# Attention of a fused vision-and-text layer: products of one tile shape, sides copied in two parts, another order on three engines

## The diff under test

The key and query tiles get 128 rows: the keys of image 0 lie in rows 0 to 63 and those of image 1 in rows 64 to 127, with zeros in the query tile where the other image's rows are, so that the scores are three products of 128 x 128 weights with 176 columns in place of two and three smaller ones. The probabilities of the third chunk are turned in three full transposes. The attention goes to three banks (one a chunk): sides first, rests last, with a zero-padded tile for the third chunk's sides. ScalarE copies the sides in two parts, writes the keys in three and normalises h1 later in its step. VectorE writes the queries in two parts, adds the embedding bias ahead of the maxima, takes the reciprocal before the statistics, and normalises the first chunk ahead of the split of the hidden layer. GpSimd splits both halves of x in one step and does the shifts and logits one step later.

```diff
...
         xnT_lo = sb("xnT_lo", [D, 2 * TOK], f32r)
         hid_hi, hid_lo = [p.rearrange("p (m n) -> p m n", m=2) for p in part[4:6]]
-        kT = sb("kT", [DA, 2 * TOK])
-        qT = sb("qT", [DA, WIDE])
+        kT = sb("kT", [128, SIDE + TOK])
+        qT = sb("qT", [128, WIDE])
         emb = sb("emb", [128, 3, XD])
...
-        side_T = sb("side_T", [SIDE, 3, 128])
+        side_T = sb("side_T", [SIDE, 2, 128])
+        side_2 = sb("side_2", [SIDE, 3, REST])
         rest_T = sb("rest_T", [128, 3, 128])
...
+        def attended(c):
+            return (B[7], B[5], B[4])[c][:, 0:XD]
         def chunk(rows, c):
...
             return rows[:, STARTS[c]:STARTS[c] + 128]
-        UP = [B[2], B[3], B[4], B[6]]
+        UP = [B[2], B[3], B[6], B[4]]
         REST_AT = (0, 2, 1)
...
                 pe.wait_ge(s_xnl, t + 1)
                 for m in range(4):
+                    if m == 3:
+                        wait(pe, s_h2, t)
                     product(pe, UP[m][:, 0:2 * TOK], wup_hi[:, m, :], wup_lo[:, m, :], xnT_hi[:],
...
                 for m in range(2):
                     last = pe.matmul(B[4][:, m * TOK:(m + 1) * TOK], chunk(qT, m),
-                                     kT[:, m * TOK:(m + 1) * TOK], start=True, stop=True)
+                                     kT[:, m * SIDE:m * SIDE + TOK], start=True, stop=True)
                 last.then_inc(s_sc, 1)
-                for m, at, key, n in ((0, 0, 0, TOK), (1, 0, STARTS[1], SIDE), (1, SIDE, TOK, REST)):
-                    first = SIDE + m * REST
-                    last = pe.matmul(B[5][m * REST:(m + 1) * REST, at:at + n], qT[:, first:first + REST],
-                                     kT[:, key:key + n], start=True, stop=True)
-                last.then_inc(s_sc, 1)
+                pe.matmul(B[5][:, 0:TOK], chunk(qT, 2), kT[:, 0:TOK], start=True, stop=True).then_inc(s_sc, 1)
...
-                flat = prob[:].rearrange("p c k -> p (c k)")
-                for c in range(3):
+                for c in range(2):
                     pe.wait_ge(s_exp, 3 * t + 1 + c)
-                    at = c * TOK + (REST if c == 1 else 0)
-                    pe.transpose(B[2][0:SIDE, c * 128:(c + 1) * 128], flat[:, at:at + SIDE], ident_s[:])
-                    if c == 1:
-                        pe.transpose(B[3][:, REST:REST + 128], flat[:, SIDE:SIDE + 2 * REST], ident_s[:])
-                for m, to in ((0, 128 + REST), (1, 0)):
-                    last = pe.matmul(B[3][m * REST:(m + 1) * REST, to:to + REST], prob[:, 2, SIDE:TOK],
-                                     ident_s[:, m * REST:(m + 1) * REST], start=True, stop=True)
+                    at = c * (TOK + REST)
+                    last = pe.transpose(B[2][0:SIDE, c * 128:(c + 1) * 128], prob_flat[:, at:at + SIDE], ident_s[:])
                 last.then_inc(s_ta, 1)
+                pe.transpose(B[3][:, 128:256], prob_flat[:, SIDE:SIDE + 2 * REST], ident_s[:])
+                pe.wait_ge(s_exp, 3 * t + 3)
+                at = 2 * TOK + SIDE
+                pe.transpose(B[4][0:SIDE, 384:512], prob[:, 2, 0:SIDE], ident_s[:]).then_inc(s_t2, 1)
+                pe.transpose(B[3][:, 256:384], prob_flat[:, at:at + 128], ident_s[:])
+                pe.transpose(B[3][:, 0:128], prob_flat[:, at - REST:at - REST + 128], ident_s[:]).then_inc(s_tr, 1)
...
                 pe.wait_ge(s_emb, t + 1)
                 pe.wait_ge(s_pa, t + 1)
+                for m in range(2):
+                    pe.matmul(attended(m), side_T[:, m, :], emb[0:SIDE, m, :], start=True, stop=False)
+                pe.wait_ge(s_p2, t + 1)
+                sides = side_2[:].rearrange("p k q -> p (k q)")
+                for m in range(2):
+                    pe.matmul(attended(2), sides[:, m * REST:m * REST + 128], emb[0:SIDE, m, :],
+                              start=(m == 0), stop=False)
                 pe.wait_ge(s_pd, t + 1)
-                for m in range(2):
-                    to = B[7][:, m * XD:(m + 1) * XD]
-                    pe.matmul(to, side_T[:, m, :], emb[0:SIDE, m, :], start=True, stop=False)
-                    pe.matmul(to, rest_T[:, REST_AT[m], :], emb[:, 2, :], start=False, stop=True)
-                for m in range(2):
-                    pe.matmul(B[7][m * REST:(m + 1) * REST, 2 * XD:3 * XD], side_T[:, 2, m * REST:(m + 1) * REST],
-                              emb[0:SIDE, m, :], start=True, stop=False)
-                pe.matmul(B[7][:, 2 * XD:3 * XD], rest_T[:, REST_AT[2], :], emb[:, 2, :], start=False,
-                          stop=True).then_inc(s_o, 1)
+                for c, done in ((2, s_o2), (0, None), (1, s_o)):
+                    last = pe.matmul(attended(c), rest_T[:, REST_AT[c], :], emb[:, 2, :], start=False, stop=True)
+                    if done is not None:
+                        last.then_inc(done, 1)
...
                 act.wait_ge(s_kq, t + 1)
                 wait(act, s_sc, 2 * t)
-                act.activation(kT[:], B[2][0:DA, 0:2 * TOK], ACT.Identity,
-                               bias=bkq_s[0:DA, :]).then_inc(s_k, 1)
+                for m, to, first, n in ((0, 0, 0, TOK), (1, SIDE, TOK, TOK), (1, 0, STARTS[1], SIDE)):
+                    last = act.activation(kT[m * DA:(m + 1) * DA, to:to + n], B[2][0:DA, first:first + n],
+                                          ACT.Identity, bias=bkq_s[0:DA, :])
+                last.then_inc(s_k, 1)
...
             def exps(t):
-                wait(act, s_ta, t)
+                wait(act, s_tr, t)
                 wait(act, s_ri, t)
...
                 act.wait_ge(s_ta, t + 1)
                 wait(act, s_o, t)
-                act.copy(side_T[:], B[2][0:SIDE, 0:384].rearrange("p (c q) -> p c q", c=3)).then_inc(s_pa, 1)
+                act.copy(side_T[:], B[2][0:SIDE, 0:256].rearrange("p (c q) -> p c q", c=2)).then_inc(s_pa, 1)
+                act.wait_ge(s_t2, t + 1)
+                act.copy(side_2[:, 0:3:2, :], B[4][0:SIDE, 384:512].rearrange("p (k q) -> p k q", k=2)
+                         ).then_inc(s_p2, 1)
...
                 if there(t):
                     keep_k(t)
-                if there(t - 1):
-                    normalise_h1(t - 1, 1 - par)
                 if there(t + 3):
...
                 if there(t + 1):
                     keep_xnT(t + 1)
+                if there(t - 1):
+                    normalise_h1(t - 1, 1 - par)
                 if there(t + 4):
...
             dve.memset(eps_s[:], EPS)
             dve.memset(rest_T[:], 0.0)
+            dve.memset(side_2[:], 0.0)
             dve.memset(hid[:, 2:4, 2 * TOK:WIDE], 0.0)
             dve.memset(hT[:, :, 2 * TOK:WIDE], 0.0)
-            dve.memset(qT[:, 2 * TOK:WIDE], 0.0)
+            dve.memset(qT[:], 0.0)
+            dve.memset(kT[:], 0.0)
+            dve.memset(prob_flat[:, 3 * TOK:], 0.0)
             dve.memset(minus_s[:], -1.0).then_inc(s_const, 1)
...
                 dve.wait_ge(s_kq, t + 1)
                 wait(dve, s_sc, 2 * t)
-                dve.tensor_scalar(qT[:, 0:2 * TOK], B[2][DA:2 * DA, 0:2 * TOK], bkq_s[DA:2 * DA, :], None,
-                                  ALU.add).then_inc(s_q, 1)
+                for m in range(2):
+                    last = dve.tensor_scalar(qT[m * DA:(m + 1) * DA, m * TOK:(m + 1) * TOK],
+                                             B[2][DA:2 * DA, m * TOK:(m + 1) * TOK], bkq_s[DA:2 * DA, :], None,
+                                             ALU.add)
+                last.then_inc(s_q, 1)
...
                 stats(turned(par), st1, s_st1)
-            def normalise_h0(t, par):
-                wait(dve, s_t1, t)
-                dve.wait_ge(s_r1[1], t + 1)
-                for c in range(3):
-                    last = dve.tensor_scalar(xn[:, c, :], turned(par)[:, c, 0:D], mv1[:, c, 0:1],
-                                             rs1[:, 1, c:c + 1], ALU.subtract, ALU.mult)
-                last.then_inc(s_xn, 1)
+            def normalise_h0(t, par, c):
+                if c == 0:
+                    wait(dve, s_t1, t)
+                    dve.wait_ge(s_r1[1], t + 1)
+                last = dve.tensor_scalar(xn[:, c, :], turned(par)[:, c, 0:D], mv1[:, c, 0:1],
+                                         rs1[:, 1, c:c + 1], ALU.subtract, ALU.mult)
+                if c == 2:
+                    last.then_inc(s_xn, 1)
...
                 dve.tensor_tensor(h0[:, par], turned(par), pos_s[:], ALU.add).then_inc(s_h0, 1)
+            def invert(t):
+                dve.wait_ge(s_exp, 3 * t + 3)
+                dve.reciprocal(rinv[:], rsum[:]).then_inc(s_ri, 1)
             def keep_rest_T(t):
-                dve.wait_ge(s_ta, t + 1)
+                dve.wait_ge(s_tr, t + 1)
                 wait(dve, s_o, t)
                 flat = rest_T[:].rearrange("p c q -> p (c q)")
-                dve.tensor_copy(flat[0:REST, 0:192], B[3][0:REST, REST:REST + 192])
-                dve.tensor_copy(flat[REST:128, 192:384], B[3][REST:128, 0:192]).then_inc(s_pd, 1)
```

(43 more changed lines are left out.)

## The program it belongs to

```python
h = concatenate([cls, patches @ W.T + b], 1) + pos_emb
h = concatenate([h, txt], axis=1)                      # (128, 176, 128)
n = layernorm(h)
embs = relu(n @ We1 + be1) @ We2 + be2                 # (128, 176, 128)
kq = relu(n @ Wk1 + bk1) @ Wk2 + bk2                   # (128, 176, 2 * 64)
K, Q = kq[..., :64], kq[..., 64:]
h = h + softmax(Q @ K.T) @ embs                        # per image
h = h + ffn(layernorm(h))                              # 8 experts, top 1024 tokens each, gelu
```

## The kernel as it stood

| what | before |
|---|---|
| time, median of 3 (lowest to highest) | 1143.61 us (1143.6 to 1145.24) |
| profiled execution: time / span | 1146.22 us / 1144.3 us |
| busy share of the span: TensorE, its weight loads | 85%, 75% |
| busy share: VectorE, ScalarE, GpSimd | 58%, 59%, 58% |
| granted TensorE clock, mean over the span | 0.918 of full speed |
| DMA traffic over the span | 99.34 MB, mean 87 GB/s |
| chain of work that ended last: TensorE, GpSimd, issue, VectorE, DMA | 62%, 15%, 10%, 9%, 2% |

### One profiled run, no edit

How to read it: one execution, slowest core, us unless ns; L and a number is a source line. 1 busy time by engine, 2 the same in 40 slices (tenths; PEclk the granted TensorE clock), 3 DMA queues, 4 the chain that set the end, 5 groups by cost and what they waited for, 6 DMA issues and landing times.

```text
span 1144.3 us, 25504 instructions
## 1 busy us (share of the span) xinstructions
PE 968.0 (85%) x7192; PEld 859.5 (75%) x7192; DVE 668.9 (58%) x2291; ACT 675.0 (59%) x1513; POOL 668.8 (58%) x772
## 2 busy tenths in 40 slices
PE   4999999999999999999999999999854549986750
PEld 3888888888888888888888888888733348876640
DVE  4566666666666666666666666666636684431110
ACT  2567766776677667667766776677535515543310
POOL 4566566655666566656566656665210057888775
PEclk8999999999999999999999999999965559998885
DMA  6233333333333333333333333334611012232332
GB/s 195 72 112 95 105 92 109 95 105 97 105 94 104 106 98 97 100 109 95 100 96 111 95 105 91 109 96 126 197 36 25 1 36 47 40 42 40 40 30 25
DMA packets 108509, 99.34 MB, mean 87 GB/s; under 512 B 35263, under 2 KB 90047, under 8 KB 108223
## 3 DMA queue, kind: packets, MB, share of 16 engines
q1 hardware_dynamic: 96063, 90.36, 27.8%
q0 software_dynamic: 11264, 8.40, 5.4%
q10 hardware_dynamic: 1152, 0.20, 0.1%
HBM read 70.92 MB, written 27.98 MB: 86 GB/s over the span
## 4 chain that ended last, share of the span: by engine, by line
PE 62%; POOL 15%; issue 10%; DVE 9%; DMA 2%; SPq 1%; ACT 0%; DVEq 0%; POOLq 0%; ACTq 0%
PE bank L387 12%; PE bank L389 10%; PE bank L388 9%; POOL out L1510 9%; PE bank L578 8%; POOL xs L1500 5%; PE bank L588 4%; PE bank L543 4%; PE bank L621 4%; DVE st L1090 3%; PE bank L622 3%; PE bank L595 2%; PE bank L626 2%; PE bank L624 2%; DVE rest_T L1132 2%
## 5 line engine op out<-in xcount | busy, mean ns | idle before, releaser
L1440 POOL TENSOR_TENSOR parts<-xs,parts 128x858 fp32r<-128x858 f32 x128 | 260.2, 2033 | 293.6 <-ACT parts L843 293.6
L860 ACT ACTIVATE shared<-bank,bup_s 128x352 f32<-128x352 f32 x256 | 134.1, 549 | 105.9 <-PE bank L389 105.9
L387 PE MATMUL bank<-parts 128*128 128x286 f32 (+1 forms) x448 | 148.7, 332 | 14.5 <-POOL parts L1440 11.4
L389 PE MATMUL bank<-parts 128*128 128x286 f32 (+1 forms) x448 | 140.6, 314 | 0.0
L388 PE MATMUL bank<-parts 128*128 128x286 f32 (+1 forms) x448 | 140.2, 313 | 0.0
L1510 POOL DMA_INDIRECT out<-lg_y,row x64 | 104.5, 1633 | 25.9 <-issue 18.6
L843 ACT CAST parts<-xs 128x858 fp32r<-128x858 f32 x128 | 115.4, 902 | 5.3 <-PE bank L389 5.1
L1500 POOL DMA_INDIRECT xs<-xm_dram,row x64 | 63.9, 999 | 92.6 <-DVE row L1365 73.4
L1452 POOL TENSOR_TENSOR rs<-rs,half_s 128x3 f32<-128x3 f32 x128 | 109.4, 855 | 10.0
L1143 DVE SCALAR_TENSOR_TENSOR h<-bank,rinv,shared 128x136 f32<-128x136 f32 x192 | 57.1, 353 | 87.0 <-PE bank L626 87.0
L387 PEld LDWEIGHTS bank<-parts 128*128 128x128 f32 x448 | 86.3, 193 | 21.4 <-issue 12.6
(11 more groups left out here) (205 smaller groups left out, 2396.1 us busy)
## 6 DMA issues: line engine op xcount, KB each, us to landing
xs<-in_x SPq DMA_DIRECT2D x128, 429.0 KB, 3.3
w_s<-in_w SPq DMA_DIRECT2D x2, 2048.0 KB
out<-h SPq DMA_DIRECT2D x64, 56.0 KB
xm_dram<-xm SPq DMA_DIRECT2D x64, 56.0 KB
out<-h SPq DMA_DIRECT2D x64, 55.5 KB
xm_dram<-xm SPq DMA_DIRECT2D x64, 55.5 KB
shared<-in_txt SPq DMA_DIRECT2D x64, 32.0 KB, 2.9
out<-h SPq DMA_DIRECT2D x64, 32.0 KB
```

The costliest lines, as they stand in the source:

```text
L387: pe.matmul(to, w_lo, x_hi, start=start, stop=False)
L389: return pe.matmul(to, w_hi, x_lo, start=False, stop=stop)
L860: act.activation(hid[:, m, 0:2 * TOK], UP[m][:, 0:2 * TOK], ACT.Relu, bias=bup_s[:, m:m + 1]).then_inc(s_ra, 1)
L1440: pool.tensor_tensor(xs_lo[:, part, :], xs[:, par, part, :], xs_hi[:, part, :].bitcast(f32), ALU.subtract).then_inc(s_xl, 1)
```

## On the chip

The changed kernel takes 1050.26 us (median of 4 runs, 1049.87 to 1050.75) against 1143.85 us before (median of 4, 1143.6 to 1145.24).

A forecast was written before the change was run, and what follows sets the result against it. TensorE was taken to bound the loop over 64 pairs. Savings of about 1.0 us less 0.3 to 0.4 returned gave 0.65 us a pair net, times 62 pairs 40 us: 1104 us, 8 times in 10 between 1080 and 1132.

The forecast's parts named there:

- the part given back on ScalarE: Loop over pairs: keys in three instructions and normalisation and rounding ahead of the relus return 0.3 to 0.4 us a pair.
- Its sum: Loop over pairs: savings on TensorE of about 1.0 us, 0.65 us a pair net, times 62 pairs 40 us.
- TensorE bounds the loop: Loop over 64 pairs: TensorE busy 48.49 of 50.00 us at clock 1.00, the other engines with 30% and more to spare.
- The scores save 0.35 us a pair: Scores on TensorE: three products of one shape take about 0.9 us in place of 1.25, saving 0.35.
- The wait ahead of the attention goes: 0.45: Ahead of the attention on TensorE: sides first and rests last remove the 0.47 us wait for the rests' copy, saving 0.45.
- The attention and the turned probabilities save 0.1 each: TensorE: attention with seven products of one shape saves about 0.1 us; turned probabilities without four narrow products, another 0.1.
- The chain counted as some 3 us: First relu through both casts and VectorE's split to the keys' second half: some 3 us, about as long as TensorE's work beside it.
- Search and experts stay as they are: Outside the loop over pairs: the search and the experts were forecast to stay unchanged.
- It could be slower if ScalarE delayed the relus: Loop: ScalarE delays relus, then keys, by over 1 us; pair grows 0.3 us, about 1163 us; chance of slower 0.07.

## Review

### Why the prediction was wrong

The prediction had the direction, the place and the kinds of saving on TensorE; what it had wrong was the part given back on ScalarE, which did not come, and the size of the savings. Its sum was less than half of the gain. The main cause of the measured outcome: TensorE sets the pair, and its pair became 1.49 us shorter (12.64 to 11.15 us), 0.69 of it by not standing idle ahead of the attention and 0.69 by products of one tile shape (scores 0.40, attention 0.15, turned probabilities 0.14), while the new orders of GpSimd, ScalarE and VectorE kept every other chain behind it (VectorE's share was not measured alone). With the attention made to wait for the rests again the kernel took 1093.6 us in place of 1050.3; with the scores of before, 1073.9; with the old orders of all three engines, 1115.9.

Step by step:

- **TensorE bounds the loop, 48.49 of 50 us busy.** Right, but by little: GpSimd's chain to the keys held them back by 0.12 us. After the change it is busy 50.00 of 50.
- **The scores save 0.35 us a pair.** Right: 0.40, and with the scores of before put back the kernel took 23.7 us more. Half of it was the 0.20 us of issue idle on the first weight load of 64 columns (508.52), gone now that the scores keep one shape. By the Trainium skill's page "TensorEngine Tiling (Array Packing)", section "Tiling Modes", changing the tiling mode drains TensorE; this trace agrees in that three of the changes, in the scores, the turned probabilities and the attention, had 0.17 to 0.20 us of idle ahead of the weight load, and the changed kernel has none there.
- **The wait ahead of the attention goes: 0.45.** Right in kind, too small: 0.69. The 0.47 us on the first matmul of the attention was counted; that stage, from the first turned row to the attention, was 0.99 us long and became 0.30. The weight load of the attention showed 0.66 us of idle where its matmul showed 0.47, and the stage shrank by about the former. With the attention alone made to wait again, the idle was 0.80 us on the weight load and 0.60 us on the matmul, and the stage grew by 0.77 us. Read the gap from start to start, not from the wait alone.
- **The attention and the turned probabilities save 0.1 each.** Near: 0.15 and 0.14, though no working stood behind them, and the four narrow products that were counted in each are two, shown as two instructions each. Neither part was put back alone.
- **Nothing was counted ahead of the keys.** 0.13 us were there: GpSimd's split of the hidden layer left TensorE's weight load idle for 0.19 us before. With the new orders of the three other engines alone the kernel took 12.6 us less (1132.9 against 1145.6).
- **0.3 to 0.4 us a pair are given back on ScalarE, because normalising h1 and rounding x ahead of the relus makes the chain from the relus to the keys too long.** This is the step that failed. Half of its reasoning came true: the first relu starts 1.00 us behind the start of the up product, where it was 0.77. But the chain behind it got shorter at two other engines. GpSimd subtracts 0.08 us after the first rounding ends (503.82 to 503.90), where it came 0.48 us after (503.69 to 504.17), held by its split of x and its root; and VectorE's subtraction for the second half takes 0.55 us in place of 0.81. The chain counted as some 3 us, from the first relu to the end of that subtraction, takes 2.62 us (502.75 to 505.37) in place of 2.89 (502.61 to 505.50), and the second half of the keys starts at 505.49. The keys wait for nothing, and nothing is given back. Moving the normalisation of h1 was not a cost: with that move alone undone, and GpSimd's shifts coming late as in the changed kernel, the kernel took 1120.2 us, 70 us more. The chain of before, on ScalarE, GpSimd and TensorE:

```profile
503.20 0.49 ACT L865 CAST parts<-shared 128x352 fp32r<-128x352 f32 x1
...
504.17 0.95 POOL L1445 TENSOR_TENSOR parts<-shared,parts 128x352 fp32r<-128x352 f32 x1
...
505.17 0.19 PEld L387 LDWEIGHTS bank<-parts,wkq_lo 128*128 128x128 f32 x1 [0.19 <-POOL parts L1445]
```

- **Search and experts stay as they are.** Right: from the first count to the end 286.3 us before and 285.8 us after.
- **It could be slower if ScalarE delayed the relus.** The danger was real and lay elsewhere: with GpSimd's order alone put back the kernel took 1199.2 us, slower than before. The prediction looked for the next chain on ScalarE and VectorE and left out GpSimd, whose chain to the keys (rounded hidden layer, split of x, root, subtraction) ended at 505.12: the keys started at 505.17, where they could have started at 505.05, 0.13 us behind the last matmul of the projection (504.92). This chain, 0.12 us behind TensorE, was the next bound. With the old orders of all three engines, 1.01 us a pair of TensorE's gain comes back ahead of the keys, 0.83 us of it as a wait. With GpSimd's alone put back, the wait is 2.0 us a pair, and the granted clock falls to half in every third pair on top of it.

The parts do not add up: the shorter TensorE order with the old orders gains 30 us (1145.6 to 1115.9), the new orders alone 13 us, both together 94 us. Each acts on one of two chains of nearly the same length, and once one is shorter the other holds the loop.

In numbers, of the 54 us between the forecast 40 us and the measured 93.6, about 22 (0.35 us times 62) are the give-back that did not come, and about 30 (0.49 us times 62) are savings that were counted too small, half of them ahead of the attention and a quarter, counted at nothing, ahead of the keys.

### What to carry to other kernels

Take a bounding engine's order apart from start to start of its stages; the waits and the idle at a change of tile shape appear there in full, and waits alone tell too little. Before pricing what a shorter order gains, find the second longest chain: here it ended 0.12 us behind, and the same edit is worth 30 us without and 94 us with the moves that shorten that chain. Moves in the orders of several engines form one schedule: undone together they cost 66 us, ScalarE's alone 70, GpSimd's alone 149. An estimate of what the lower clock took of the 149 is 30 us (1.5 us in every third of 62 pairs).

### What the runs showed of the hardware

**VectorE and GpSimd in each other's way.** VectorE's subtraction of 128 x 352 took 0.81 us before (504.69 to 505.50) while GpSimd's of the same size ran (504.17 to 505.12), and 0.55 us after, where GpSimd's ends as it starts (503.90 to 504.85, VectorE at 504.82). The rows of VectorE in the trace of before, five pairs (durations in ns, lowest, median, highest), and of after:

```profile
L1058 DVE TENSOR_TENSOR parts<-shared,parts x5: 797/807/824, 504.7 to 555.2; 128x352 fp32r<-128x352 f32 x5
```
```profile
L1074 DVE TENSOR_TENSOR parts<-shared,parts x5: 545/547/557, 504.8 to 549.5; 128x352 fp32r<-128x352 f32 x5
```

An overlap of 0.43 us cost 0.26 us. With VectorE first, in the kernel with the old orders of all three engines, VectorE's took 0.53 us (502.41 to 502.94) and GpSimd's, started at 502.61, took 1.11 us in place of 0.95. The Trainium skill's page "SBUF — State Buffer", section "SBUF: two separate sides", says that the two share one pair of ports, that a VectorE operation with two SBUF inputs and a GpSimd operation that reads SBUF exclude each other, and that the one which starts first keeps it to its end. The direction agrees, as in both cases the one that came second was the slower; the size does not quite, as by a full block VectorE's would have ended about 0.55 us after 505.12, at 505.67, and it ended at 505.50.

**The clock after short idle times.** In the kernel with GpSimd's order of before, TensorE stood idle 1.85 us ahead of the keys in every pair. In every third pair its granted clock fell to 0.50, from 2.4 to 1.2 GHz, soon after that idle time (idle to 529.20, the lower clock from 529.6 to 533.0 us); twelve embedding matmuls then took 2.62 us in place of 1.55. Three pairs took 13.15, 13.15 and 14.69 us (attentions at 537.01, 550.16, 563.31 and 578.00). Why the pairs between them, with the same idle time, kept the full clock stays open. In the kernels whose waits stayed at 0.5 to 0.8 us a pair the granted clock of the loop was 1.00.
